# Writing out the TensorE program of an expert stage, 39 tiles without a loop

### What does this kernel compute?

```python
x = x + xattn(layernorm(x), ctx, ctx, mask, ...)      # ends ahead of the stage in question
# the mixture of experts, on layernorm(x)
gate_logits = jnp.einsum('bsd,ed->bse', x, gate_w)
top_v, top_i = jax.lax.top_k(gate_logits, TOP_K)
gates = jax.nn.softmax(top_v, axis=-1)
combine = jnp.sum(jax.nn.one_hot(top_i, NUM_EXPERTS, dtype=x.dtype) * gates[..., None], axis=-2)
out = jnp.zeros_like(x)
for e in range(NUM_EXPERTS):
    h = jax.nn.relu(jnp.einsum('bsd,fd->bsf', x, w1[e]))
    y = jnp.einsum('bsf,df->bsd', h, w2[e])
    out = out + combine[..., e, None] * y
```

### What was edited?

TensorE's program of the expert stage is a plain Python loop over all 39 tiles, so that every tile is written out with constants for its number. The word and the shift of a tile's expert are constants too, and each word now holds six experts and not seven, so VectorE packs six and one memset goes. The order of products and waits stays. The programs of the other engines keep their loops.

```diff
--- before.py
+++ after.py
@@ -224,8 +224,8 @@
         carry = used[:, pairs:4 * pairs].rearrange("p (k a s) -> p k a s", a=3, s=ST)
         in_row = x_sb[:, 0:TOPK * NT * P // (2 * D), :].rearrange("p t d -> p (t d)").bitcast(F16).rearrange(
             "p (k r) -> p k r", r=P)
-        exp_f = carve(WORDS * SPAN + 1)
-        exp_part = picked[:, 0:WORDS, 0:SPAN + 1]
+        exp_f = carve(WORDS * SPAN)
+        exp_part = picked[:, 0:WORDS, 0:SPAN]
         exp_word = gate_c[:, 0:WORDS]
         exp_i = carve(WORDS).bitcast(I32)
         slot_f = carve(ST)
@@ -627,11 +627,11 @@
                 wait(pe, gT_done, j)
                 transpose(gT_ps, xg_sb[:, par], 2 * DC, gTps_done, ident16[:, :])
 
-            words = [pe.value_load(exp_i[0:1, w:w + 1], min_val=0, max_val=E ** (SPAN + 1) - 1) for w in range(WORDS)]
-
-            def expert(j, w):
-
-                return (words[w] >> ((j - w * SPAN) * 3)) & (E - 1)
+            words = [pe.value_load(exp_i[0:1, w:w + 1], min_val=0, max_val=E ** (SPAN) - 1) for w in range(WORDS)]
+
+            def expert(j):
+
+                return (words[j // SPAN] >> (j % SPAN * 3)) & (E - 1)
 
             def layer1(j, par, w, f):
 
@@ -657,13 +657,13 @@
                 if f == FC - 1:
                     last.then_inc(yps_done, 1)
 
-            def step4(j, par, w):
+            def step4(j, par):
 
                 if live(j + 2, ST):
                     rows_T(j + 2, par)
-                w2_of = pairs_of(E + expert(j, w))
+                w2_of = pairs_of(E + expert(j))
                 if live(j + 1, ST):
-                    w1_of = split(expert(j + 1, w))
+                    w1_of = split(expert(j + 1))
                     wait(pe, gT_done, j + 2)
                 wait(pe, y_done, j - 1)
                 for f in range(FC):
@@ -672,25 +672,14 @@
                         layer1(j + 1, 1 - par, w1_of, f)
             rows_T(0, 0)
             rows_T(1, 1)
-            w1_of = split(expert(0, 0))
+            w1_of = split(expert(0))
             wait(pe, gT_done, 1)
             for f in range(FC):
                 layer1(0, 0, w1_of, f)
             pe.wait_ge(wlo_done, SPLIT + 2)
 
-            for w in range(WORDS):
-                first, end = w * SPAN, min((w + 1) * SPAN, ST)
-                if w == 0:
-                    step4(0, 0, 0)
-                    step4(1, 1, 0)
-                    first = 2
-                if end + 1 >= ST:
-                    for j in range(first, end):
-                        step4(j, j % 2, w)
-                else:
-                    with pe.Fori(first // 2, end // 2) as i:
-                        for u in range(2):
-                            step4(i * 2 + u, u, w)
+            for j in range(ST):
+                step4(j, j % 2)
 
         @block.scalar
         def _(act):
@@ -1301,7 +1290,7 @@
             chain(nc.vector.tensor_reduce(exp_f[:, 0:ST], exp_cmp[:, :, :], AX.X, ALU.add))
             chain(ts(exp_f[:, 0:ST], exp_f[:, 0:ST], float(E - 1), None, ALU.min))
 
-            for i in range(SPAN + 1):
+            for i in range(SPAN):
                 last = nc.vector.tensor_scalar(exp_part[:, :, i], exp_f[:, i:i + (WORDS - 1) * SPAN + 1:SPAN], float(E ** i), None, ALU.mult)
             chain(last)
             chain(nc.vector.tensor_reduce(exp_word[:, :], exp_part[:, :, :], AX.X, ALU.add))
```

### What did one profiled run look like?

How to read it: one execution, slowest core, us unless ns; L and a number is a source line. 1 busy time by engine, 2 the same in 40 slices (tenths; PEclk the granted TensorE clock), 3 DMA queues, 4 the chain that set the end, 5 groups by cost and what they waited for, 6 DMA issues and landing times. The chain is left out here.

```text
span 538.6 us, 11731 instructions
## 1 busy us (share of the span) xinstructions
PE 412.0 (76%) x2724; PEld 265.4 (49%) x2724; DVE 354.2 (66%) x1061; ACT 278.5 (52%) x655; POOL 232.6 (43%) x281
## 2 busy tenths in 40 slices
PE   6687446666669879651189999999999999999980
PEld 2343234444435546331166666666666666666650
DVE  2698759989817588879846666556656556666650
ACT  0576636666866667565035444445454454544540
POOL 0444529656314344313434444455444444444331
PEclk9799758999979696655579999999999999999995
DMA  6688820011561111600012222222222222222211
GB/s 189 225 252 271 341 122 1 1 39 39 169 223 52 57 58 58 225 21 0 9 40 38 43 40 39 39 40 39 39 40 41 44 44 39 40 49 39 30 21 19
DMA packets 22589, 41.96 MB, mean 78 GB/s; under 512 B 3393, under 2 KB 17090, under 8 KB 21410
## 3 DMA queue, kind: packets, MB, share of 16 engines
q1 hardware_dynamic: 12770, 23.01, 12.9%
q0 software_dynamic: 7488, 10.23, 11.6%
q10 hardware_dynamic: 2304, 8.39, 4.7%
HBM read 29.95 MB, written 9.57 MB: 73 GB/s over the span
## 5 line engine op out<-in xcount | busy, mean ns | idle before, releaser
L645 PE MATMUL bank<-x_sb,w_sb 128*128 128x256 f16 x624 | 141.7, 277 | 0.2
L868 ACT COPY work<-bank 128x256 f32<-128x256 f32 x156 | 58.1, 372 | 134.3 <-PE bank L646 132.2
L1338 DVE TENSOR_TENSOR work<-bank,work 128x256 f32<-128x256 f32 x156 | 66.1, 424 | 91.3 <-ACT work L868 91.3
L646 PE MATMUL bank<-x_sb,w_sb 128*128 128x128 f16 x624 | 123.9, 222 | 0.0
L655 PE MATMUL bank<-w_sb,x_sb 128*128 x312 | 119.5, 384 | 5.2 <-issue 5.2
L980 POOL DMA_INDIRECT out<-x_sb,row_sb x39 | 62.1, 1592 | 87.6 <-DVE x_sb L1352 84.0
L645 PEld LDWEIGHTS bank<-x_sb,w_sb 128*128 x624 | 61.6, 99 | 49.0 <-issue 12.0
L656 PE MATMUL bank<-w_sb,x_sb 128*128 x312 | 85.0, 273 | 0.0
L1342 DVE SCALAR_TENSOR_TENSOR x_sb<-work,x_sb 128x256 f16<-128x256 f32 x156 | 65.4, 419 | 5.8 <-ACT x_sb L873 2.1
L873 ACT ACTIVATE x_sb<-work 128x256 f16<-128x256 f32 x156 | 65.3, 419 | 6.8 <-DVE work L1338 6.8
L646 PEld LDWEIGHTS bank<-x_sb,w_sb 128*128 x624 | 61.5, 99 | 6.0 <-issue 0.2
(11 more groups left out here) (170 smaller groups left out, 750.7 us busy)
## 6 DMA issues: line engine op xcount, KB each, us to landing
w_sb<-in_w ACTq DMA_DIRECT2D x16, 512.0 KB, 4.4
w_sb<-in_w SPq DMA_DIRECT2D x8, 1024.0 KB, 7.1
x_sb<-in_ctxT SPq DMA_DIRECT2D x16, 128.0 KB, 3.6
w_sb<-in_xq SPq DMA_DIRECT2D x4, 512.0 KB, 6.4
x_sb<-in_xr SPq DMA_DIRECT2D x1, 2048.0 KB, 8.5
w_sb<-w_sb SPq DMA_DIRECT2D x16, 128.0 KB, 2.4
out<-wkv_sb SPq DMA_DIRECT2D x16, 128.0 KB, 1.7
x_rows<-vgb_sb SPq DMA_DIRECT2D x16, 128.0 KB, 1.8
```

What stands on the lines that cost most here:

```text
L645: nc.tensor.matmul(dst, w_hi, g, start=(c == 0), stop=False)
L646: last = nc.tensor.matmul(dst[:, 0:P], w_lo, g[:, 0], start=False, stop=(c == DC - 1))
L868: nc.scalar.copy(h_sb[:, q * 2 * P:(q + 1) * 2 * P].rearrange("p (f t) -> p f t", f=2), lead_of(q)).then_inc(hlead_done, 1)
L1338: nc.vector.tensor_tensor(h, rest_of(q), h, ALU.add).then_inc(hsum_done, 1)
```

### What were the times without the change?

| | before |
|---|---|
| time, median of 3 runs | 535.97 us (535.48 to 538.31) |
| the profiled execution | 540.42 us, span 538.6 us |
| TensorE products (PE) | 412.0 us busy, 76% of the span, 2,724 instructions |
| weight loads (PEld) | 265.4 us, 49% |
| VectorE (DVE) | 354.2 us, 66% |
| ScalarE (ACT) | 278.5 us, 52% |
| GpSimd (POOL) | 232.6 us, 43% |
| instruction queues q8 and q14 | 27 packets, 0.34 MB |
| 420 to 440 us: PE / DVE / ACT / POOL busy | 19.45 / 11.80 / 9.95 / 9.02 us of 20 |

### What was expected?

The prediction took TensorE to set the pace of the expert stage. From 535.97 us it subtracted 17 x 1.1 = 18.7 us, giving 517.3, put at 518 us, between 513 and 528.

### What happened to the run time?

Faster: a run takes 4.6% less time than it did.

The changed kernel took 512.9 us (median of 4 runs, 510.79 to 514.98) against 537.14 us for the kernel before (4 runs, 535.48 to 540.21): 24.2 us less, a ratio of 0.9542 with a 95% interval of 0.9472 to 0.9613. Forecast were 518 us, in a range of 513 to 528.

What follows compares the result with a forecast made beforehand.

Steps and rivals of the forecast that it cites:

- What bounds the stage: Expert stage: TensorE's products follow almost without a gap; the other engines wait, GpSimd's scatter up to 2.9 us.
- Where the gain comes from: TensorE's expert loop: the jump and the register arithmetic behind waits go, saving 18.7 us, all on the path.
- the lookup stays: Head of each tile on TensorE: the lookup of the expert remains in the straight code; no size given.
- The size: 34 looped tiles in 17 passes: 12.83 - 2 x 5.82 = 1.19 us a pass, taken as 1.1, 18.7 us in all.
- The pair of tiles it read: TensorE's loop, transposes at 424.65, 431.09 and 437.48 us: a pair takes 12.83 us, 6.4 us a tile.
- tile 36: Tile already written out in the kernel before, taken as the new form: 0.35 + 0.87 + 4.60 = 5.82 us.
- small waits that might appear: Allowance in each of 17 passes of TensorE's loop: the saving of 1.19 us was taken as 1.1.
- The way to the other side: TensorE's instruction supply: 1 us stall a tile loses 34 us against 18.7 gained, kernel 551 us; chance of slower 0.06.

### Why was the prediction right in kind and too small in size?

**What bounds the stage: right.** The prediction said that TensorE sets the pace of the expert stage and that GpSimd's scatter could follow a shorter tile. In the changed kernel a tile takes 5.73 us instead of 6.48, and the scatter still waits 1.4 us on average for its tile; no wait of TensorE was put down to another engine.

**Where the gain comes from: right, and the larger part of it is the arithmetic, not the jump.** The prediction named the jump back and the register arithmetic behind waits, and did not split them. The main cause of the 24.2 us is the arithmetic for the counts of the waits. Over the 34 tiles that were in loops the changed kernel needs 194.7 us against 220.5 us, 25.8 us less. Straight code that still has the tile's number in a register needs 210.6 us: without jumps 9.9 us are gained, and with constants in place of the register the other 15.9 us. The 9.9 us are about the most that the jumps can have cost, since that straight code also ran 66 register instructions fewer for the lookup of the expert; by an estimate these were worth about 7 of them. With the register in the counts of the waits alone the stretch is 209.0 us, 14.3 us more than with constants; with the register in the shift of the expert alone it is 197.6 us. The prediction said that the lookup stays; it does, but its shift by a register went, and that was worth 2.9 us. And with all counts constant and five unused register instructions put into each tile it is 209.3 us, the kernel 527.03 us in place of 512.9: it is the instructions, not the kind of wait. They cost time because TensorE's queue, which carries them out, was nearly full: in the changed kernel five register instructions, 124 ns apart, already fill 0.62 of the 0.66 us of a chunk (the six products for 128 hidden values), and those hide behind the products; of 170 added ones, which take the queue 97 ns each, 86 ns each showed.

The cost of an added register instruction is more than its row: 36 ns in the row, 97 ns to the start of the next one, 86 ns in the time.

**The size: the step that failed.** The prediction took 1.1 us for each of 17 passes, 18.7 us; the stretch of these passes gave 25.8, 1.52 us a pass. Three things made the term too small:

- The pair of tiles it read took 12.83 us, one of the shorter ones. The mean over all 17 is 220.5 / 17 = 12.97 us, and the first pass of each of the six loops took more than any other, 13.06 to 13.20 us. The pair it read was the last tile of one loop and the first of the next; what it took for a jump back was the end of a loop, a branch of 83 ns where the jumps back took 227 to 245. One pair in the middle of the stage cannot show the spread. That is 17 x 0.14 = 2.4 us.
- It took tile 36, the one already in straight code, for the new form at 5.82 us. The new tile takes 5.73 on average. Tile 36 stood right behind a loop's exit, and from its transposes to its second chunk of 128 hidden values it took 0.35 + 0.87 = 1.22 us; the same tile in the changed kernel took 0.22 + 0.80 = 1.02. That is 34 x 0.09 = 3.2 us.
- It cut the 1.19 us a pass from its own sum down to 1.1, for small waits that might appear. None appeared, TensorE was busy for 194.70 of the 194.70 us: 17 x 0.09 = 1.5 us.

18.7 + 2.4 + 3.2 + 1.5 = 25.8. The allowance and one sample each for the old tile and the new one all erred to the same side, and the time, 512.9 us, fell 0.1 us below the range's lower end of 513. The time hides a part of the miss: the prediction started from 535.97 us and forecast 18 us less, but in the comparison the kernel before took 537.14 us, and the change saved 24.2.

**The way to the other side: not seen.** The prediction feared a stall of 1 us a tile for instructions. The code of the stage grew from 17 tiles to 39, by 22 and not by 34, since the bodies of the loops held 12; instruction queue q8 moved 27 packets in place of 14, and the tiles kept to 5.5 to 5.8 us each.

### What carries over to other kernels?

Where an engine sets the pace, see whether its queue is as full as the engine itself. Here it was full for 0.62 of a chunk's 0.66 us, and 170 register instructions more cost 14.6 us, though TensorE counted as busy for 207.99 of that stretch's 209.32 us. Count the queue's instructions between two products, take the time from the start of one to the start of the next and not the length of its row, and see what is left of the products' time. To size what a loop costs, take the whole stretch divided by its passes rather than one pass, and do not take the first tile behind a loop for one in the middle of straight code (here 5.82 us against 5.73). Here constants in the counts of the waits were worth 14.3 us, the absence of jumps 9.9 at the most.

### What was not expected of the hardware?

- A register addition or exclusive-or of 36 ns on TensorE's queue took 97 ns of the queue and lengthened a dense stream of products by 86 ns on average, 14.6 us for 170 of them. The 1,560 that the changed kernel runs with its products, five in a chunk, hid behind them wherever a chunk took its 0.66 us.
- Announcing the jump back made the kernel slower, 548.13 us against 537.89, and left the branch at its 229 ns; one entry into a loop stalled for 2.58 us in the profiled execution, and from 395 to 400 us the mean granted clock was 0.78.
